# A feed-forward loop spread over four groups, with normalisation on ScalarE and routing two groups at a time

**Profiler page.** How to read it: one execution, slowest core, us unless ns; L and a number is a source line. 1 busy time by engine, 2 the same in 40 slices (tenths; PEclk the granted TensorE clock), 3 DMA queues, 4 the chain that set the end, 5 groups by cost and what they waited for, 6 DMA issues and landing times. The chain is left out here.

```text
span 959.2 us, 36089 instructions
## 1 busy us (share of the span) xinstructions
PE 807.2 (84%) x15682; PEld 684.2 (71%) x15682; DVE 599.0 (62%) x1402; ACT 542.1 (57%) x794; POOL 503.6 (52%) x816
## 2 busy tenths in 40 slices
PE   0999989999999999999999998555555554999993
PEld 0788778888889888888888987343333332899972
DVE  3478777877777777777767776134444447444436
ACT  2577667776777777777777776222222222366640
POOL 6655546556655545655655555314444446377760
PEclk9999999999999999999999999576666676999997
DMA  9709981021000000000000000000000000233429
GB/s 250 231 4 235 246 228 42 14 78 34 3 14 25 14 15 25 14 4 3 4 3 3 4 3 3 1 1 23 24 23 24 23 23 31 74 108 105 110 65 257
DMA packets 76604, 57.39 MB, mean 60 GB/s; under 512 B 4784, under 2 KB 70064, under 8 KB 76320
## 3 DMA queue, kind: packets, MB, share of 16 engines
q1 hardware_dynamic: 71248, 44.51, 17.6%
q0 software_dynamic: 5200, 10.57, 3.5%
HBM read 25.14 MB, written 29.92 MB: 57 GB/s over the span
## 5 line engine op out<-in xcount | busy, mean ns | idle before, releaser
L501 POOL TENSOR_TENSOR a_prob<-a_prob,a_rtotal 128x512 f32<-128x512 f32 x128 | 134.3, 1071 | 142.6 <-DVE a_rtotal L403 142.5
L407 DVE TENSOR_TENSOR a_o_lo<-a_pair,a_o_hi 128x1024 f16<-128x1024 f32 x64 | 78.4, 1225 | 89.3 <-ACT a_o_hi L322 89.3
L303 ACT ACTIVATE a_qT<-a_pair 128x1024 f32<-128x1024 f32 x64 | 65.6, 1025 | 108.1 <-PE a_pair L35 108.1
L313 ACT ACTIVATE a_prob<-a_prob 128x512 f32<-128x512 f32 x128 | 78.2, 630 | 37.0 <-DVE a_prob L393 36.9
L1083 POOL DMA_INDIRECT y_rows<-f_ys,f_xs x78 | 74.7, 958 | 36.8 <-issue 22.2
L241 PEld LDWEIGHTS a_pair<-a_pT,a_v 64*64 64x64 f32 x4096 | 66.7, 136 | 31.7 <-issue 31.6
L393 DVE TENSOR_TENSOR a_prob<-a_pair,a_top 128x512 f32<-128x512 f32 x128 | 82.4, 685 | 2.2
L390 DVE TENSOR_REDUCE a_top<-a_pair 128x16 f32<-128x1024 f32 x64 | 77.7, 1214 | 7.1 <-PE a_pair L218 7.1
L241 PE MATMUL a_pair<-a_pT,a_v 64*64 64x64 f32 x4096 | 75.7, 223 | 4.6 <-ACT a_pT L317 3.8
L398 DVE TENSOR_REDUCE a_total<-a_prob 128x16 f32<-128x1024 f32 x64 | 77.4, 1209 | 1.4 <-ACT a_prob L313 1.4
L218 PEld LDWEIGHTS a_pair<-a_kT,a_qT 64*64 64x64 f32 x4096 | 73.0, 135 | 6.1 <-issue 2.2
(11 more groups left out here) (223 smaller groups left out, 2684.9 us busy)
## 6 DMA issues: line engine op xcount, KB each, us to landing
rows<-a_blank SPq DMA_DIRECT2D x16, 1056.0 KB, 9.6
f_xs<-rows SPq DMA_DIRECT2D x39, 132.0 KB, 2.3
a_raw<-in_late SPq DMA_DIRECT2D x10, 256.0 KB, 2.8
x_gated<-in_x SPq DMA_DIRECT2D x4, 512.0 KB, 7.9
x_all<-y_rows SPq DMA_DIRECT2D x8, 256.0 KB, 5.1
c_all<-y_rows SPq DMA_DIRECT2D x8, 256.0 KB, 5.3
out<-x_gated SPq DMA_DIRECT2D x8, 256.0 KB, 2.5
y_rows<-f_ys,f_xs POOLq DMA_INDIRECT x78, 2.3
```

The lines of the kernel that those rows point to most:

```text
L313: nc.scalar.activation(prob[:, n % 2, r], prob[:, n % 2, r], ACT.Exp, scale=SCALE).then_inc(exp_done, 1)
L407: nc.vector.tensor_tensor(o_lo[:].rearrange("p c b s -> p b c s"), pair[2].rearrange("p b (c s) -> p b c s", c=8), o_hi[:].rearrange("p c ...
L501: nc.gpsimd.tensor_tensor(p, p, rtotal[:, r].unsqueeze(2).to_broadcast([P, 8, S]), ALU.mult).then_inc(prob_done, 1)
```

**Starting point.**

| | before |
|---|---|
| time, median of 3 | 956.0 us (955.54 to 957.05) |
| profiled execution | 961.0 us, span 959.2 us |
| TensorE busy | 807.2 us (84%) |
| VectorE busy | 599.0 us (62%) |
| ScalarE busy | 542.1 us (57%) |
| GpSimd busy | 503.6 us (52%) |
| mean granted TensorE clock, share of full | 0.911 |
| start of the loop (first transpose) | 616.3 us |

**Computes.**

```python
# end of the attention layer: x is [4096,128]
h = gelu(x @ fc1_w + fc1_b)            # 128 -> 512, exact gelu
ff = h @ fc2_w + fc2_b                 # 512 -> 128
x = layernorm(x + ff, ln3_g, ln3_b)
x = x_in + tanh(g_xattn) * x           # the residual stream "r"
# mixture of experts on m = layernorm(r)
shared = silu(m @ Wg_s.T) * (m @ Wu_s.T) @ Wd_s.T
probs = sigmoid(m @ Wr.T + rb)         # 8 experts
scores, idx = top_k(probs, 2)
out = shared
for e in range(8):
    out = out + cw[..., e:e+1] * expert_e(m)   # cw: score where e was picked, 0 elsewhere
return x + tanh(g_ffn) * out
```

**Patch.** The loop's order is spread over steps: in step k TensorE does the first product of group k+1, the logits of group k-3, the second product of group k, the transpose of group k-2 and that of x for group k+2; the other engines follow suit. ScalarE applies both normalisations (scale and shift per row), with the shift worked out on GpSimd. Routing takes two groups (eight tiles) at once. The rows to be sent are kept for all 32 tiles, the second copy is made by a DMA, and the sends begin in the loop's turn 7 of GpSimd's program, two tiles to a turn, with all others behind. Six shared groups instead of four stand ahead of the routed blocks, the first of them inside the loop's last steps.

```diff
-S_AHEAD = 4
+S_AHEAD = 6
+BATCH = 2
+SEND_FROM = 6
+NQ, TQ = NG // BATCH, BATCH * TG
...
-        pay = sb("pay", [P, 2, 2, TG, ROW])
+        st3, mv3, stm, mvm = sb("st3", [P, TG, 6]), sb("mv3", [P, TG, 2]), sb("stm", [P, TG, 6]), sb("mvm", [P, 2, TG, 2])
+        var3, rstd3, shift3 = sb("var3", [P, TG]), sb("rstd3", [P, TG]), sb("shift3", [P, TG])
+        mean3, meanm = sb("mean3", [P, TG]), sb("meanm", [P, TG])
+        varm, rstdm, shiftm = sb("varm", [P, TG]), sb("rstdm", [P, 2, TG]), sb("shiftm", [P, 2, TG])
+        pay = sb("pay", [P, 2, SLOTS, ROW])
...
         @block.sync
         def _(sp):
+            for g in range(NG):
+                sp.wait_ge(m_done, g + 1)
+                sp.dma_start(pay[:, 1, tiles(g), 0:P], pay[:, 0, tiles(g), 0:P]).then_inc(m_copied[g // BATCH], 16)
             sp.wait_ge(table_done, 1)
-            for n in range(2):
-                sp.wait_ge(sent[n], 16 * 2 * TG * (NG // 2))
+            sp.wait_ge(sent, 16 * 2 * SLOTS)
...
             def logits(g):
+                q, half = g // BATCH, g % BATCH
                 pe.wait_ge(mT_lo_done, g + 1)
-                if g > 0:
-                    pe.wait_ge(at_sum, g)
+                if half == 0 and q > 0:
+                    pe.wait_ge(logit_done, q)
+                if half == 1 and q > 0:
+                    pe.wait_ge(at_sum, q)
                 for t in range(TG):
                     cols = slice(GT * g + t * P, GT * g + t * P + P)
-                    ins = mm3(nc, ps[:, S_PS, t * EXP:(t + 1) * EXP], mT_hi[:, cols], mT_lo[:, cols], net.router_hi[:], net.router_lo[:])
+                    n = half * TG + t
+                    ins = mm3(nc, ps[:, S_PS, n * EXP:(n + 1) * EXP], mT_hi[:, cols], mT_lo[:, cols], net.router_hi[:], net.router_lo[:])
                 ins.then_inc(logits_full, 1)
...
             turn_x(0)
-            for g in range(NG + 1):
-                if g < NG:
-                    first(g)
-                if g > 0:
-                    turn_m(g - 1)
-                if g + 1 < NG:
-                    turn_x(g + 1)
-                if g > 0:
-                    logits(g - 1)
-                if g < NG:
-                    second(g)
-                if g > 0:
-                    count(g - 1)
-            for g in range(S_AHEAD):
+            for k in STEPS:
+                if group(k + 1):
+                    first(k + 1)
+                if group(k - 3):
+                    logits(k - 3)
+                if group(k):
+                    second(k)
+                if group(k - 2):
+                    turn_m(k - 2)
+                if k == NG + 2:
+                    shared_gates(0)
+                if k % 2 == 1 and batch((k - 5) // 2):
+                    count((k - 5) // 2)
+                if k >= -1 and group(k + 2):
+                    turn_x(k + 2)
+            for g in range(1, S_AHEAD):
                 shared_gates(g)
-                if g > 0:
-                    shared_down_product(g - 1)
+                shared_down_product(g - 1)
...
+            def standard(g):
+                act.wait_ge(shift3_done, g + 1)
+                for t in range(TG):
+                    ins = nc.scalar.activation(z[:, t, :], z[:, t, :], ACT.Identity, bias=shift3[:, t:t + 1], scale=rstd3[:, t:t + 1])
+                ins.then_inc(scaled3, 1)
+
+            def normed(g):
+                act.wait_ge(shiftm_done, g + 1)
+                for t in range(TG):
+                    ins = nc.scalar.activation(pay[:, 0, TG * g + t, 0:P], r[:, TG * g + t, :], ACT.Identity, bias=shiftm[:, g % 2, t:t + 1],
+                                               scale=rstdm[:, g % 2, t:t + 1])
+                ins.then_inc(m_done, 1)
...
-            def copy_m(g):
-                act.wait_ge(m_done, g + 1)
-                nc.scalar.activation(pay[:, g % 2, 1, :, 0:P], pay[:, g % 2, 0, :, 0:P], ACT.Copy).then_inc(m_copied, 1)
...
             x_high(0)
-            for g in range(NG + 1):
-                if g < NG:
-                    gelu(g)
-                if g > 0:
-                    m_high(g - 1)
-                if g + 1 < NG:
-                    x_high(g + 1)
-                if g > 0:
-                    exponential(g - 1)
-                if g < NG:
-                    copy_m(g)
-            for g in range(S_AHEAD):
+            for k in STEPS:
+                if group(k - 3):
+                    m_high(k - 3)
+                if k >= 0 and group(k + 1):
+                    x_high(k + 1)
+                if group(k - 2):
+                    normed(k - 2)
+                if group(k - 1):
+                    standard(k - 1)
+                if group(k + 1):
+                    gelu(k + 1)
+                if k % 2 == 0 and batch((k - 4) // 2):
+                    exponential((k - 4) // 2)
+                if k == NG + 2:
+                    silu(0)
+                    silu(1)
+            for g in range(1, S_AHEAD):
...
             def gated(g):
-                dve.wait_ge(moments3, g + 1)
+                dve.wait_ge(scaled3, g + 1)
+                nc.vector.tensor_tensor(z[:], z[:], net.gate_gain[:].unsqueeze(1).to_broadcast([P, TG, P]), ALU.mult).then_inc(gained3, 1)
+                dve.wait_ge(gained3, g + 1)
+                nc.vector.tensor_tensor(r[:, tiles(g)], z[:], r[:, tiles(g)], ALU.add).then_inc(r_done, 1)
+                dve.wait_ge(r_done, g + 1)
                 for t in range(TG):
-                    ins = nc.vector.scalar_tensor_tensor(out=z[:, t, :], in0=z[:, t, :], scalar=mv[:, t, 0:1], in1=net.gate_gain[:],
-                                                         op0=ALU.subtract, op1=ALU.mult)
-                ins.then_inc(gained3, 1)
-                dve.wait_ge(root3, g + 1)
-                dve.wait_ge(gained3, g + 1)
+                    ins = nc.vector.bn_stats(stm[:, t, :], r[:, TG * g + t, :])
+                ins.then_inc(sums_m, 1)
+                dve.wait_ge(sums_m, g + 1)
                 for t in range(TG):
-                    ins = nc.vector.scalar_tensor_tensor(out=r[:, TG * g + t, :], in0=z[:, t, :], scalar=rstd[:, 0, t:t + 1],
-                                                         in1=r[:, TG * g + t, :], op0=ALU.mult, op1=ALU.add)
-                ins.then_inc(r_done, 1)
-                dve.wait_ge(r_done, g + 1)
-                stats_of(lambda t: r[:, TG * g + t, :], sums_m, moments_m, g)
-
-            def normed(g):
-                dve.wait_ge(root_m, g + 1)
-                if g > 1:
-                    dve.wait_ge(sent[g % 2], 16 * 2 * TG * (g // 2))
-                for t in range(TG):
-                    ins = nc.vector.tensor_scalar(pay[:, g % 2, 0, t, 0:P], r[:, TG * g + t, :], mv[:, t, 0:1], rstd[:, 1, t:t + 1],
-                                                  ALU.subtract, ALU.mult)
-                ins.then_inc(m_done, 1)
+                    ins = nc.vector.bn_aggr(mvm[:, g % 2, t, :], stm[:, t, :])
+                ins.then_inc(moments_m, 1)
...
             x_low(0)
-            for g in range(NG + 1):
-                if g + 1 < NG:
-                    x_low(g + 1)
-                if g > 0:
-                    m_low(g - 1)
-                    add_bias(g - 1)
-                if g < NG:
-                    residual(g)
-                if g > 0:
-                    route(g - 1)
-                if g < NG:
-                    gated(g)
-                if g > 0:
-                    place(g - 1)
-                if g < NG:
-                    normed(g)
+            for k in STEPS:
+                if group(k - 3):
+                    m_low(k - 3)
+                if k >= 0 and group(k + 1):
+                    x_low(k + 1)
+                if k % 2 == 0 and batch((k - 6) // 2):
+                    place((k - 6) // 2)
+                if k % 2 == 0 and batch((k - 4) // 2):
+                    add_bias((k - 4) // 2)
+                if k % 2 == 1 and batch((k - 5) // 2):
+                    route((k - 5) // 2)
+                if k == NG + 3:
+                    product(0)
+                    product(1)
+                if group(k - 1):
+                    gated(k - 1)
+                if group(k):
+                    residual(k)
             block_table()
...
-            def root_of(n, moments, eps, root, g):
-                pool.wait_ge(moments, g + 1)
-                nc.gpsimd.tensor_scalar(var[:, n, :], mv[:, :, 1], EPS, None, ALU.add).then_inc(eps, 1)
-                pool.wait_ge(eps, g + 1)
-                nc.gpsimd.tensor_tensor(rstd[:, n, :], var[:, n, :], net.half_neg[:, 0:TG], ALU.pow).then_inc(root, 1)
-
-            def send(g):
+            def root_3(g):
+                pool.wait_ge(moments3, g + 1)
+                nc.gpsimd.tensor_scalar(var3[:], mv3[:, :, 1], EPS, None, ALU.add).then_inc(eps3, 1)
+                nc.gpsimd.tensor_scalar(mean3[:], mv3[:, :, 0], -1.0, None, ALU.mult).then_inc(eps3, 1)
+                pool.wait_ge(eps3, 2 * g + 2)
```

(237 more changed lines are left out.)

9 lines of the change are left out of this document (3 added, 6 removed).

**Outcome.** Change in run time: -3.4%.

| | before | changed kernel |
|---|---|---|
| time, median | 956.52 us (955.54 to 958.34, 4 runs) | 923.87 us (921.58 to 926.41, 4 runs) |
| profiled execution | 961.0 us, span 959.2 us | 921.58 us, span 919.8 us |
| TensorE busy, mean granted clock | 807.2 us, 0.911 | 775.0 us, 0.938 |
| GpSimd busy | 503.6 us | 507.8 us |

The ratio is 0.966, 95% interval 0.9635 to 0.9685: faster by 32.7 us.

The account below looks back on a forecast made before the run. The prediction took latency to bound the loop and GpSimd's sends and scatters to hold the end; 16 us from the earlier last send plus 8 us at the end, 24 off 956, gave 932 us, range 914 to 950.

Parts of the forecast that it names:

- The loop is bound by latency: Feed-forward loop: 23.85 us per group with TensorE busy 55%; after the spread 12.5 us per step, between 10.6 and 16.
- VectorE's 3.6 us: Between two second products in the loop: VectorE's residual with its statistics and the split of the next x, estimated 3.6 us.
- The gain isn't kept whole: Behind the loop: 58 sends left on GpSimd take 73 us, so the last lands at about 805 us, 16 us earlier.
- a landing at 805 us: Last send on GpSimd: lands at about 805 us instead of 821.4, from statistics ready at about 730 us plus 73 us.
- The blocks and their scatters follow unchanged: Behind the last send: the 39 blocks with their 98 us of scatters stay as before.
- Two shared groups less behind the scatters save 8 us: Kernel's end: no product is waited for after combining starts, saving about 8 us of the 22 us behind 937.21.
- The first term: Last send behind the loop: lands 16 us earlier, so combining starts at 921 instead of 937 us.
- the second: End of the kernel: two shared groups less behind the scatters, about 8 us saved.

**Why the prediction was right, and where its sizes were off.**

The main cause of the 32.7 us is the order of work in the feed-forward loop. In the kernel before one group's turn was one chain. These pieces of it lie between one second product and the next (chain of waits of the kernel before):

```profile
723.58 0.64 DVE f_best_at L930 x5
...
729.86 1.12 DVE f_pay L906 x4
...
731.66 1.28 ACT L802
732.96 2.42 ACT f_h L802 x4
```

Routing, normalisation, a table load of ScalarE and the GELU each stood there for the whole core, and the turn took 23.85 us. Spread over steps they run beside TensorE, and a step takes 10.0 us. With the new order and the normalisations put back on VectorE the kernel took 928.0 us against 957.9 for the kernel before beside it, nearly all of the gain; with the normalisations moved to ScalarE and the old order it took 976.4 us against the same 957.9; with the old order and TensorE kept busy, so that its clock rose from 0.64 to 0.91 in the loop, it took 952.1 us against 961.1 beside it, with turns of 21.3 us. So the unloaded VectorE is not the cause, and a raised clock without the new order gives 9 us by the times (14 in the trace), about 2.6 us of each turn.

The new order needs the clock that it brings about, though. In its chain stand the second product, 3.69 us where it was 6.3, and a first product, whose 12 matrix products took 5.1 us at the loop's start at a clock of 0.52 and 2.6 us right after at 1.00:

```profile
612.60:617.60 5.00, 4.93 (x13) 1.83 (x14) 0.01 (x1) 2.65 (x4) 0.00 (x0) 0.52 0.00 0
619.70:622.30 2.60, 2.58 (x12) 1.28 (x13) 0.00 (x0) 1.72 (x3) 0.00 (x0) 1.00 0.00 0
```

By these rows a step at the low clock would be about 5 us longer, 15 us, and over seven steps the sends would end some 35 us later, which is as much as the whole gain. That is an estimate: no run has the new order at the low clock. Nor do the runs separate the parts of the new order (the spread over steps, routing two groups at a time, the copy by DMA).

The Trainium skill, "TensorE: Matmul & The Clock Gate", section "What's actually happening", says that activity lifts the clock from 1.2 to 2.4 GHz; the traces agree, with 0.64 granted where TensorE is busy for 54% and 0.96 where it is busy for 73%.

Step by step:

- The loop is bound by latency, and the spread leaves VectorE's 3.6 us and TensorE's own work between two second products: right in kind. VectorE's part was 3.2 us. The step was put at 12.5 us (range 11 to 15) and measured 10.0, with one of 11.5 in which the clock had fallen (0.50 from 679 to 682 us): mis-sized. I let the clock decide between 8 and 13 us of TensorE and took a middle (3.6 and these make 11.6 to 16.6, not the 10.6 to 16 that I gave). The granted clock was 0.96, and TensorE's part of the chain was only 6.7 us, less than the 8, since its transposes run while VectorE works and don't lengthen the chain. The loop alone became 90 us shorter (the last second product ends 84.0 us behind the loop's start, before 173.8).
- The gain isn't kept whole, since the sends now stand behind the loop: right, and the largest effect in the profile. The last send landed 31.6 us earlier from the loop's start, so 58 of the 90 us were given back to 64 sends of 1.26 us each, one after the other on GpSimd. TensorE had nothing to do for 42.0 us. With half of the sends left out the kernel took 897.0 us in a single execution, 37.1 us less from the loop's start than with all. The forecast was a landing at 805 us, 189 us from the loop's start; it was 173.5, because the step was shorter than forecast; the 58 sends behind the loop took the 73 us forecast for them.
- The blocks and their scatters follow unchanged: right. From the landing of the last send to the last scatter it was 109.2 us before and 110.3 us after.
- Two shared groups less behind the scatters save 8 us: this term missed. From the last scatter to the end it was 28.6 us before and 25.8 after, 2.8 us. I counted VectorE's sums alone. What bounds the tail now is the load of the results: 16 loads of 256 KB and 8 stores. The waits (engine, line, what ended the wait, us in total, times, longest) of the changed kernel behind 893 us:

```profile
DVE x_all L1021 <- DMA c_all<-y_rows: 8.7, 8, 6.2
```

All eight groups wait for their load, and in these last 20 us the DMA engines move 281 GB/s at a busy share of 1 (columns as in the stretches above):

```profile
900.00:920.00 20.00, 0.00 (x0) 0.00 (x0) 11.73 (x17) 0.00 (x0) 0.00 (x0) 0.50 1.03 281
```

The chain there runs through SyncE, which issues the loads one after the other at 0.4 to 1.2 us each; no run separates these issues from the transfers. In the kernel before it was one wait of 6.6 us, since the loads ran in the shadow of TensorE's last products. With four shared groups ahead instead of six the end came 2.5 us later in the trace; the timed runs of it scatter too widely (925.6 to 936.7 us, median 933.1) to show that or to rule out the 8 us. In this tail the Trainium skill's "DMA: Bandwidth & Descriptors", section "Specifications", has a limit of about 358 GB/s for device memory per core; the trace stays below it with its mean of 281.

Sum by the traces: 31.6 us at the last send, less 1.1 in the blocks, and 2.8 in the tail make 33.3 us. Forecast were 16 and 8, together 24. The first term was too small by about 15 us and the second too large by 5; that the two errors go opposite ways, and the forecast of 932 us is off by only 8, is luck.

**What to carry to other kernels.**

Where a loop over tiles is one chain across all engines, spreading it over steps takes away all that does not have to stand between two uses of the busiest engine; price the new step by the chain that stays, at the clock that a busier TensorE is granted. Then ask where the work went that used to run in the loop's shadow: here 64 indirect stores of 1.26 us on one engine, not the loop, became the bound, and took 58 of 90 us back. Moving an operation to an idle engine is worth little while the other has slack (here 2.8 us in the traces), and costs time inside a chain where the new engine is slower at it.

**What the runs showed of the hardware.**

- The same attention program ahead of the loop ended between 610.2 and 622.8 us in seven profiles. Differences of some per cent behind it are read from the loop's start.
- ScalarE took 0.48 us for a 128x128 scale and shift with two operands per partition, VectorE 0.34 to 0.35 us for the same.
- An indirect store of 128 rows kept GpSimd for 0.96 us, and in a row of them one began every 1.26 us.
- 52 products of 256 columns per turn that nobody reads, in TensorE's waits, lifted the clock in the old loop from 0.64 to 0.91, and the whole kernel took 1.1% less time (ratio 0.9889, 0.9851 to 0.9927).
